# Another order of the instruction lists of four engines in a chunked delta-rule attention kernel

## The diff under test

All four lists of steps get another order, and the table of who uses the two wide PSUM banks in which order (`WIDE`) another one with it. The steps themselves are the same. Three things can be seen in the lists. The seven projection slices of an own turn that stood back to back on TensorE (XQ 0 to 3, XK 0 to 2) stand in ones and twos between other steps. The seven pieces of the output projection, all at the end of a turn's list before, stand apart from each other, with steps of the same turn between them. Most steps of a turn run one pass of the loop later than before, some two, and `turn_o` and `gated` three; the loop has three more passes. The lists of ScalarE and VectorE are cut here to their beginnings.

```diff
@@ -381,9 +381,9 @@
         clear(nc, S.values())
 
 
-WIDE = (("qc", "project", 0), ("vT", "project", 1), ("bc_a", "mix", 1), ("v", "project", 0), ("vhat", "project", 1),
-        ("bc_c", "mix", 1), ("kT", "inverse", 1), ("q", "project", 0), ("k", "project", 0), ("oT", "finish", 1),
-        ("gate", "finish", 0))
+WIDE = (("q", "project", 2), ("bc_c", "mix", 3), ("gate", "finish", 2), ("k", "project", 2), ("vT", "project", 2),
+        ("kT", "inverse", 2), ("bc_a", "mix", 2), ("v", "project", 1), ("oT", "finish", 4), ("qc", "project", 0),
+        ("vhat", "project", 2))
 XQ, XK, XV = range(3)
 NAMES = "qkv"
 
@@ -798,22 +798,22 @@
                 need(pool, from_s, from_s.upto(j - 1))
                 counted(pool.tensor_tensor(decayed_query(), M["q"][:, :], block_decay(i, 0), ALU.mult), "qp")
 
-            for j in range(slots + 1):
-                start_inverse(j)
-                decayed_q(j - 1)
-                longer_decays(j - 1, 0)
-                place_query_scores(j - 1)
-                longer_decays(j - 1, 1)
-                longer_decays(j - 1, 2)
-                longer_decays(j - 1, 3)
-                soft_rest(j)
-                place_inverse(j)
-                longer_decays(j - 1, 4)
-                place_turned(j)
-                soft_add(j)
-                query_key(j)
-                longer_decays(j - 1, 5)
-                longer_decays(j - 1, 6)
+            for j in range(slots + 4):
+                place_turned(j - 3)
+                soft_add(j - 3)
+                decayed_q(j - 3)
+                longer_decays(j - 4, 5)
+                longer_decays(j - 4, 6)
+                longer_decays(j - 3, 0)
+                query_key(j - 3)
+                place_query_scores(j - 3)
+                longer_decays(j - 3, 1)
+                longer_decays(j - 3, 2)
+                longer_decays(j - 3, 3)
+                soft_rest(j - 2)
+                place_inverse(j - 2)
+                longer_decays(j - 3, 4)
+                start_inverse(j - 1)
 
         @block.tensor
         def _(pe):
@@ -1128,69 +1128,69 @@
                     mm = pe.transpose(out[:, u * P:(u + 1) * P], M["o"][:, u * P:(u + 1) * P], M["ident"][:, :])
                 mm.then_inc(Sm["o_turn"], 1)
 
-            for j in range(slots + 1):
-                level_x(j - 1, 2)
+            for j in range(slots + 4):
+                products(j - 3, 5)
+                level_x6(j - 3)
+                solve(j - 3, 3)
+                out_products(j - 3, 5)
+                correct6(j - 3)
+                write_state(j - 3, 3)
+                project(j - 2, XQ, (0,))
+                project(j - 2, XQ, (1,))
+                spread(j - 3, "bc_c", 0, coef, bc_c)
+                out_products(j - 3, 6)
+                project(j - 2, XQ, (2,))
+                project(j - 2, XQ, (3,))
+                products(j - 3, 6)
+                gate_rows(j - 2)
+                level_x(j - 2, 1)
+                read_state(j - 2, 0)
+                project(j - 2, XK, (0,))
+                token_sums(j - 3)
+                correct(j - 2, 1)
+                project(j - 2, XK, (1,))
+                products(j - 2, 0)
+                project(j - 2, XK, (2,))
+                solve(j - 2, 0)
+                level_x(j - 2, 2)
+                project(j - 2, XK, (3,))
+                turn_features(j - 2)
+                write_state(j - 2, 0)
+                correct(j - 2, 2)
+                hidden(j - 2)
+                turn_v(j - 2)
+                turn_k(j - 2)
+                second_layer(j - 2)
+                products(j - 2, 1)
+                level_x(j - 2, 3)
+                read_state(j - 2, 1)
+                out_products(j - 2, 0)
+                spread(j - 2, "bc_a", 1, amp, bc_a)
+                correct(j - 2, 3)
+                products(j - 2, 2)
+                solve(j - 2, 1)
+                project(j - 1, XV, (0,))
+                out_products(j - 2, 1)
+                level_x(j - 2, 4)
+                write_state(j - 2, 1)
+                correct(j - 2, 4)
+                project(j - 1, XV, (1,))
+                read_state(j - 2, 2)
+                out_products(j - 2, 2)
+                products(j - 2, 3)
+                level_x5(j - 2)
+                solve(j - 2, 2)
+                project(j - 1, XV, (2,))
+                project(j - 1, XV, (3,))
+                out_products(j - 2, 3)
+                turn_o(j - 4)
+                write_state(j - 2, 2)
+                products(j - 2, 4)
                 project_q_carry(j)
-                products(j - 1, 0)
-                write_state(j - 1, 0)
-                project(j - 1, XK, (3,))
-                turn_features(j - 1)
-                correct(j - 1, 2)
-                products(j - 1, 1)
-                hidden(j - 1)
-                read_state(j - 1, 1)
-                level_x(j - 1, 3)
-                turn_v(j - 1)
-                second_layer(j - 1)
-                products(j - 1, 2)
-                solve(j - 1, 1)
-                spread(j - 1, "bc_a", 1, amp, bc_a)
-                write_state(j - 1, 1)
-                correct(j - 1, 3)
-                products(j - 1, 3)
-                project(j, XV, (0,))
-                level_x(j - 1, 4)
-                project(j, XV, (1,))
-                correct(j - 1, 4)
-                read_state(j - 1, 2)
-                project(j, XV, (2,))
-                project(j, XV, (3,))
-                solve(j - 1, 2)
-                level_x5(j - 1)
-                products(j - 1, 4)
-                correct5(j - 1)
-                write_state(j - 1, 2)
-                predict(j - 1)
-                read_state(j - 1, 3)
-                level_x6(j - 1)
-                solve(j - 1, 3)
-                products(j - 1, 5)
-                write_state(j - 1, 3)
-                correct6(j - 1)
-                spread(j - 1, "bc_c", 0, coef, bc_c)
-                turn_k(j - 1)
-                read_state(j, 0)
-                token_sums(j - 1)
-                level_x(j, 1)
-                products(j - 1, 6)
-                correct(j, 1)
-                project(j, XQ, (0,))
-                project(j, XQ, (1,))
-                project(j, XQ, (2,))
-                project(j, XQ, (3,))
-                project(j, XK, (0,))
-                project(j, XK, (1,))
-                project(j, XK, (2,))
-                turn_o(j - 1)
-                gate_rows(j)
-                solve(j, 0)
-                out_products(j - 1, 0)
-                out_products(j - 1, 1)
-                out_products(j - 1, 2)
-                out_products(j - 1, 3)
-                out_products(j - 1, 4)
-                out_products(j - 1, 5)
-                out_products(j - 1, 6)
+                correct5(j - 2)
+                out_products(j - 2, 4)
+                read_state(j - 2, 3)
+                predict(j - 2)
@@ -1480,50 +1480,50 @@
-            for j in range(slots + 1):
-                take_features(j - 1)
-                take_raw(j - 1, XK)
-                hidden_silu(j - 1)
-                gate_tanh(j - 1)
-                silu_of(j - 1, XQ)
-                take_x(j - 1, 3)
-                square_q(j - 1)
-                take_v(j - 1)
-                take_w(j - 1, 1)
-                beta_exp(j - 1)
-                soft_abs(j - 1)
-                soft_exp(j - 1)
-                take_x(j - 1, 4)
...
+            for j in range(slots + 4):
+                normed(j - 3)
+                gate_tanh(j - 2)
+                take_features(j - 2)
+                take_raw(j - 2, XK)
+                hidden_silu(j - 2)
+                take_v(j - 2)
+                take_k(j - 2)
+                silu_of(j - 2, XQ)
+                take_x(j - 2, 3)
+                beta_exp(j - 2)
+                soft_abs(j - 2)
+                take_w(j - 2, 1)
+                soft_exp(j - 2)
...
@@ -1852,67 +1852,67 @@
-            for j in range(slots + 1):
-                new_state(j - 1, 0)
-                conv_tap(j - 1, XQ, 2)
-                finish_scale(j - 1)
-                pick(j - 1, 0)
-                turn_inverse(j - 1, 2)
-                scale_up(j - 1, 1)
-                right_side(j - 1, 1)
-                pick(j - 1, 1)
-                logits(j - 1)
-                scale_up(j - 1, 2)
-                decay_logits(j - 1)
-                invert(j - 1, 3)
-                new_state(j - 1, 1)
...
+            for j in range(slots + 4):
+                gate_norm(j - 2)
+                pick(j - 2, 0)
+                turn_inverse(j - 2, 2)
+                new_state(j - 2, 0)
+                conv_tap(j - 2, XK, 0)
+                logits(j - 2)
+                scale_up(j - 2, 1)
+                right_side(j - 2, 1)
+                decay_logits(j - 2)
+                invert(j - 2, 3)
+                conv_tap(j - 2, XK, 1)
+                turn_inverse(j - 2, 3)
+                scale_up(j - 2, 2)
...
```

(97 more changed lines are left out.)

## The program it belongs to

```python
q = short_conv(x @ Wq.T, conv_q)          # causal conv of 4 taps, then silu; k and v alike
v_hat = einsum('bthk,vk->bthv', k, Wsv);  e = v_hat - v
s = stack([l2(e), l1(e), 1 - cos(v_hat, v)])
beta = sigmoid(mlp_b(s));  amp = mlp_a(s)
g = -exp(A_log) * softplus(k / |k| * amp + dt_bias)
def step(S, (q_t, k_t, v_t, g_t, b_t)):
    S = S * exp(g_t)[..., None]
    delta = (v_t - k_t @ S) * b_t
    S = S + outer(k_t, delta)
    return S, (q_t * scale) @ S
o = rmsnorm(scan(step)) * norm_w * sigmoid(gate(x))
y = o.reshape(B, T, 16 * 128) @ Wo.T
```

## The kernel as it stood

| what | value |
|---|---|
| median of 3 runs | 2281.08 us (2249.11, 2281.08, 2315.16) |
| profiled execution, its own time | 2269.14 us |
| its span, slowest core / fastest core | 2267.4 us / 2233.3 us |
| TensorE (PE) busy | 2060.8 us, 91% |
| VectorE (DVE) busy | 1821.6 us, 80% |
| ScalarE (ACT) busy | 1686.0 us, 74% |
| GpSimd (POOL) busy | 677.4 us, 30% |
| mean granted clock of TensorE, core 0 | 0.890 |

### Its profile

How to read it: one execution, slowest core, us unless ns; L and a number is a source line. 1 busy time by engine, 2 the same in 40 slices (tenths; PEclk the granted TensorE clock), 3 DMA queues, 4 the chain that set the end, 5 groups by cost and what they waited for, 6 DMA issues and landing times. The chain is left out here.

```text
span 2267.4 us, 100511 instructions; the slowest of 8 cores (2233.3 to 2267.4 us)
## 1 busy us (share of the span) xinstructions
PE 2060.8 (91%) x40520; PEld 1403.6 (62%) x40520; DVE 1821.6 (80%) x5563; ACT 1686.0 (74%) x5000; POOL 677.4 (30%) x1173
## 2 busy tenths in 40 slices
PE   6989999999999999999899999999998989897888
PEld 3445666666666666666666666666665656665653
DVE  7648989888888888898888888888888888896513
ACT  3378888888888788888878787878788888886211
POOL 4103333332333223333233333233333233331200
PEclk9877899999999798999989898989899999997679
DMA  4000000000000000000000000000000000002001
GB/s 143 1 15 17 3 18 3 18 4 18 3 3 18 3 18 3 19 3 18 3 8 14 3 18 3 19 3 18 3 18 3 18 4 3 3 3 79 3 1 42
DMA packets 15987, 33.90 MB, mean 15 GB/s; under 512 B 2716, under 2 KB 5544, under 8 KB 15144
## 3 DMA queue, kind: packets, MB, share of 16 engines
q1 hardware_dynamic: 15240, 26.17, 3.6%
q10 hardware_dynamic: 288, 1.31, 0.2%
HBM read 25.11 MB, written 2.36 MB: 12 GB/s over the span
## 5 line engine op out<-in xcount | busy, mean ns | idle before, releaser
L837 PE MATMUL h_ps_wide<-yT,wqkv 128*128 128x512 f32 x1152 | 637.8, 678 | 2.9 <-PEq L86 1.9
L1202 ACT ACT_TABLE_LOAD x321 | 411.8, 1283 | 5.6
L770 POOL TENSOR_TENSOR h_del<-h_u,h_del 128x512 f32<-128x512 f32 x64 | 109.1, 1704 | 1014.0 <-DVE h_del L1660 1014.0
L837 PEld LDWEIGHTS h_ps_wide<-yT,wqkv 128*128 128x128 f32 x1152 | 219.5, 213 | 171.7 <-issue 164.7
L1708 DVE TENSOR_SCALAR h_keys<-h_keys 128x512 f32<-128x512 f32 (+2 forms) x640 | 275.3, 453 | 11.6
L1742 DVE TENSOR_TENSOR h_keys<-h_keys,h_decay_up 128x512 f32<-128x512 f32 x384 | 259.6, 676 | 6.9 <-PE h_ps_low L962 1.2
L962 PE MATMUL h_ps_low<-h_keys 128*32 128x16 f32 (+1 forms) x6656 | 157.1, 199 | 26.6 <-ACT h_lower L1365 17.9
L988 PEld LDWEIGHTS h_ps_bt<-h_N,xl 32*32 32x32 f32 x8192 | 97.3, 114 | 120.1 <-issue 61.7
L1550 DVE SCALAR_TENSOR_TENSOR h_keys<-raw,conv_tab,h_keys 128x512 f32<-128x512 f32 x192 | 163.2, 850 | 2.2 <-ACT h_keys L1229 1.9
L1550 DVE SCALAR_TENSOR_TENSOR h_v<-raw,conv_tab,h_v 128x512 f32<-128x512 f32 x192 | 160.6, 836 | 5.4 <-ACT h_v L1229 5.3
L1433 ACT COPY h_w<-h_ps_chain 128x128 f32<-128x128 f32 x256 | 68.1, 266 | 116.5 <-PE h_ps_chain L1075 114.5
(11 more groups left out here) (235 smaller groups left out, 4885.8 us busy)
## 6 DMA issues: line engine op xcount, KB each, us to landing
wqkv<-in_wq SPq DMA_DIRECT2D x16, 256.0 KB, 2.7
wqkv<-in_wk SPq DMA_DIRECT2D x16, 256.0 KB, 3.4
wqkv<-in_wv SPq DMA_DIRECT2D x16, 256.0 KB, 3.9
yT<-in_wo SPq DMA_DIRECT2D x1, 4096.0 KB, 13.5
f_x<-in_x SPq DMA_DIRECT2D x2, 1024.0 KB, 11.6
f_w<-in_ffn_w SPq DMA_DIRECT2D x4, 256.0 KB, 4.3
f_x<-in_x SPq DMA_DIRECT2D x4, 256.0 KB, 7.7
x<-in_x SPq DMA_DIRECT2D x1, 1024.0 KB, 15.3
```

The source lines that it names most:

```text
L837: mm = pe.matmul(out[:, :], M["wqkv"][:, n % 2, x, t * P:(t + 1) * P], M["yT"][:, t, i * TT:(i + 1) * TT], start=(t == 0), stop=(t == sh.k ...
L1202: nc.scalar.preload_act_table_set(name)
```

## Forecast, written ahead of the run

The prediction took TensorE to bound the kernel: 2281 us less 35 for the clock and 20 for the output projection gave 2226 us, range 2160 to 2285 us, with 0.56 for faster by over 2%.

## On the chip

The kernel now needs 5.7% less time.

| | before | after |
|---|---|---|
| median | 2273.81 us (2249.11 to 2315.16, 4 runs) | 2136.67 us (2132.35 to 2208.84, 4 runs) |
| profiled execution, its own time | 2269.14 us | 2135.71 us |
| span, slowest / fastest core | 2267.4 / 2233.3 us | 2133.1 / 2100.3 us |
| mean granted clock of TensorE over the cores | 0.889 to 0.907 | 0.935 to 0.955 |

The ratio is 0.9426, 95% interval 0.9374 to 0.9477: 5.7% faster, about 130 us. It lies outside the range that was forecast, on the fast side. All ratios leave disturbed executions out, so they are not exactly the quotients of the medians.

The account below looks back on a forecast made before the run.

Parts of the forecast that it names:

- TensorE bounds, so the time can only come from its idle time and its clock: Steady turns: TensorE busy 476.6 of 510 us; no step added or removed, idle some 130 us, granted clock 0.91.
- The granted clock gives back a fifth of 175 us, 35 us, and little comes of the idle time by itself: Steady turns: 350 us at low clock, full clock would return 175; a fifth expected, 35 us, little from idle time.
- A hole in front of the projection burst lets the clock fall, and the burst of wide matmuls runs at the low clock: Before a projection burst TensorE was busy 2.39 of 4 us; clock fell to 0.50 for about 12 us, through the burst.
- The split of the projection burst feeds VectorE and ScalarE more evenly, so fewer holes open: Projection burst broken into ones and twos: more even feeding, fewer holes before TensorE; part of the 35 us expected.
- Output projection, 20 us: Last four turns: about 12 us each; placed between other steps it fills recurrence waits, saving about 8 each, some 20 us.
- Strongest way to the other side, single wide matmuls delaying the chain of inverse and state: More short holes and clock falls, 1 us more in each of 64 turns: 2325 us; slower by over 2%: 0.09.

## Looking back

### Why the change gained more than twice what was predicted

**The main cause.** The new lists are 5.7% faster because TensorE, busy nine tenths of the time in both, waits less for steps of the other three engines and so keeps its high clock. In the steady turns, 106 of the 134 us between the two profiled executions, its idle time fell by 47 us and the busy time of the same instructions by 60 us (40 and 69 as the mean of the cores); its time at the lower clock level fell from 338 to 179 us per core. Most of it, 87 of 109 us as the mean of the cores, came in the two of four kinds of turns in which TensorE had stood 1.6 and 2.2 us before one matmul. Three edits show that the gain rests on the order: putting the read of the state directly behind its last write (earlier even than the old order had it) took the changed kernel from 2137 to 2305 us; putting the projection slices back together took it to 2240 us; giving GpSimd alone its old list took it to 2270 us, that is, the time of before. The time at the lower level (405, 285 and 432 us, against 179) and TensorE's idle time (185, 155 and 148 us, against 107, mean of the cores) rose each time.

**"TensorE bounds, so the time can only come from its idle time and its clock": right.** In the steady turns the sum closes with these two terms.

**"The granted clock gives back a fifth of 175 us, 35 us, and little comes of the idle time by itself": the step that failed, by its size.** The steady turns gave 106 us, not 35. The fifth had no row behind it: the time at the low level fell by 159 of 338 us, nearly half, and the busy time that came back was 60 us. The idle time, put at nearly nothing, was another 47. They come together: behind a hole, TensorE's next matmuls ran slower too.

**"A hole in front of the projection burst lets the clock fall, and the burst of wide matmuls runs at the low clock": a misreading.** The clock fell in a hole in which TensorE waited 1.6 us for the third new state, which stood on VectorE behind a long scaling of keys and queries. The wide matmuls in that stretch were three slices of the key, which began 11 us later, 2.5 us before the clock rose again. The seven slices that the change splits run in the next turn, for 6.3 us at a granted clock of 1.00. Their kind of turn had the fewest falls before (0.12) and gained nothing (29.6 to 29.7 us). A second kind of turn had its own hole of 2.2 us, at the read of the state for the next turn; moving that read alone in the kernel before took it away, and the turn went from 32.4 to 30.0 us. The list of waits names both.

**"The split of the projection burst feeds VectorE and ScalarE more evenly, so fewer holes open": not what the split does in the kernel before, though the new order needs it.** With the slices regrouped the changed kernel lost about 100 of its 130 us, but not by a hole in front of them. In the new order the slices stand on TensorE while a result makes its way over two other engines and back. Regrouped, they stood ahead of the token sums; the wait of TensorE's weight load for the features rose from 10.6 to 72.8 us and that of its matmul from 6.5 to 28.8.

**Output projection, 20 us: right in sum, wrong in its source.** Behind the steady turns 22 us were gained (27 as the mean of the cores), but with the seven pieces put back at the end only 8.5 us were lost, hardly clear of the noise. The other part belongs to the rest of the new order and was not taken apart.

**Strongest way to the other side, single wide matmuls delaying the chain of inverse and state: in part seen, but outweighed.** TensorE's wait for a new state before line 1062 fell from 33.2 to 6.9 us and the falls of the clock from 45 to 27 per core. A wait in the chain of the inverse did open, 0.4 us before and 48.2 after; whether the single wide matmuls made it was not tried:

```profile
PE h_ps_bt L1036 <- ACT h_x L1410: 0.4, 1, 0.4
```

```profile
PE h_ps_bt L1036 <- ACT h_x L1410: 48.2, 52, 1.9
```

**What was left out: GpSimd.** Its list was not in the forecast at all. VectorE's conv steps for keys and values got 35 us shorter in all. The Trainium skill says under "Who interferes with whom" of "SBUF — State Buffer" that a VectorE instruction with two inputs in SBUF contends with a GpSimd instruction that reads SBUF; the trace agrees in kind: before, the same step took 868 ns on average while GpSimd ran and 746 otherwise. That is not the main cause: the keys' step stayed at 741 or 742 ns in all three runs that lost the gain, and cutting GpSimd's two longest steps short made the kernel before only 26 us faster. GpSimd counted in another way. In its old list a reset of 0.3 us stands behind a step that waits for ScalarE; with that list in the changed kernel VectorE waited 59 us in all for the reset, and the kernel lost 133. The reset was not moved by itself, so its share of the 133 is read from the waits. In the kernel before, the same list cost VectorE 5 us there: an order is good or bad only against the other three.

**What stays open.** No small edit of the kernel before reached the gain: one read of the state moved gave 30 us, and with a second step moved to its new place it was 5% slower than before. The gain belongs to the four lists together; how much each holds by itself was tried for GpSimd's alone, and the new order of the two wide PSUM banks was never tried alone. How the 107 us of the steady turns divide between clock and waits is an account, not an experiment: adding 7 matmuls inside the 1.6 us hole, in one turn of four, made the kernel before 0.5% faster (interval up to 1.000) and took 4 us of low clock out of that turn, but it also put a wait of 1.3 us elsewhere in it, so it doesn't settle the clock's share.

### What to carry to other kernels

When engines run fixed lists and one of them is nine tenths busy, look at each of its holes as a round trip: find the step that sends the result out and the one that takes it back, and put independent long work between those two, not anywhere. Check the engine that seems idle as well, since a tiny step queued behind one that waits can hold the busy engines up for far longer than it takes (0.3 us here, and 59 us of waits in all). Read which step a hole waits for before you name its cause: here the clock fell at the hole, and the wide matmuls came only 11 us later. Move steps of all lists together and measure: two steps moved to where the new order has them made the old one 5% slower.

### What the runs showed of the hardware

TensorE's clock fell behind short holes in a dense stream: in the kernel before, 1.6 us of idle time before the matmul of line 1062 were followed by 13.7 us at a granted clock of 0.50, and in the two kinds of turns with a hole of 1.6 and 2.2 us it fell about once per turn (0.98 and 1.04), in the kind with a hole of 1.1 us 0.71 times, in the kind with the least idle time 0.12 times. The Trainium skill says in "TensorE: Matmul & The Clock Gate", section "The HAM clock gate", that the throttled state is the default and activity releases it; the trace agrees, with 0.50 behind the hole and 1.00 again after TensorE had been busy for 13.6 of those 13.7 us.

A third level stands in the clock records beside the two: 13/16 of the full clock, for 52 to 148 us of the steady turns on six cores of the kernel before. One such stretch, in the opening turns of core 0:

```profile
187.60:214.90 27.30, 26.16 (x609) 16.36 (x608) 20.48 (x62) 21.43 (x56) 8.80 (x14) 0.81 0.11 32
```

A conv step on VectorE took 868 ns on average while a GpSimd instruction ran and 746 ns otherwise, in the same execution; the median was 746 ns either way, so fewer than half of the overlaps cost anything.

Adding work to the kernel before did not cost time where it stood in such a hole (105 matmuls of 128x128 into columns that nobody reads, ratio 0.9953), and cost more than its own length where it stood ahead of another wait (120 of them, 26 us at the high clock, ratio 1.0158, 36 us).
